# Six-row fills, bias lines by TensorE, an earlier load of K and x, and gates one half round earlier in a gated cross-attention and expert kernel

## The edit

**Six-row fills.** Rows ROW0 = 5 to 10 of the 16 rows d now hold the three parts of both halves. For slots used a second time (quads 4 to 7) zeros and bias are moved as six rows, and max rows always as six; before, all were 16. `zerosb` and `bias_line` lie on 128 partitions, and a fill reads rows eight apart. `max_part` and `max_rows` keep 48 columns or rows, so that `max_part` needs no zeros.

**Who issues.** ScalarE issues the zeros and the bias of slot 1 and the max rows of pairs 0 to 2 (ACT_MAX = 3); SyncE issues all product rows.

**Bias lines.** All eight lines are placed by TensorE and copied by ScalarE (`LINE_AT`). `place` is filled with zeros by ScalarE and gets its ones by one GpSimd operation.

**Loads.** x and K of batch 3 are loaded ahead of pair 0. In the loop, K and V of a batch and x of the next are loaded together behind the product rows of even rounds. V of samples 0 to 11 comes in three loads.

**Order of small work.** Fills of ones and zeros move between engines; pair 3's steps move to round 0's second half; the moments of batch 3 move ahead of the loop.

**Round 16.** The exponential of group 0's gates is issued at (16, 0, 3) instead of (16, 1, 0). The attention sum of pair 13 moves from (17, 0, 0) and (17, 0, 1) to (16, 1, 3), ahead of the last gate steps. The residuals of groups 3 to 7 move from GpSimd to VectorE. The mask of group 1 moves behind the first sum of experts of group 0.

```diff
-    LINES = 2
+    FILLED = 2 * PARTS
+    ROW0 = DH - PARTS
+    BAND = 88
+        ACT_MAX = 3
+        LINE_AT = {(0, 0, 2): 2, (0, 1, 2): 3, (1, 0, 1): 4, (1, 1, 0): 5, (1, 1, 3): 6, (2, 0, 1): 7}
+        def every(t, r, Q):
+            d0, d1 = (0, ROWS) if Q < SLOTS else (ROW0, ROW0 + FILLED)
+            return t[STEP * d0 + r:STEP * (d1 - 1) + r + 1:STEP], [d1 - d0, HP, 512]
+        def clear_max(queue, Q):
+            if Q >= SLOTS:
+                queue.wait_ge(s_sc2, 4 * CH * (Q - SLOTS + 1))
+            else:
+                queue.wait_ge(s_ones[Q], FILLS[Q])
+            dst, shape = every(stack, MAX_ROW, Q)
+            queue.dma_start(dst[:, Q % SLOTS, :, 0:512], every(zerosb, 0, Q)[0][:, None, :].to_broadcast(shape)
+                            ).then_inc(s_stack[2 * Q % len(s_stack)], 16)
+        def bias_to_stack(queue, Q):
+            queue.wait_ge(s_line, Q + 1)
+            dst, shape = every(stack, BIAS_ROW, Q)
+            line = every(bias_line, 0, Q)[0]
+            queue.dma_start(dst[:, Q % SLOTS, :, 512:1024],
+                            line[:, None, 512 * Q:512 * Q + 512].to_broadcast(shape)
+                            ).then_inc(s_stack[2 * Q % len(s_stack)], 16)
+        def max_to_stack(queue, p):
+            queue.wait_ge(s_mTc, p + 1)
+            c0, at = 256 * (p % 2), STEP * ROW0 + MAX_ROW
+            queue.dma_start(stack[at:at + STEP * (FILLED - 1) + 1:STEP, (p // 2) % SLOTS, :, c0:c0 + 256],
+                            max_rows[:, p % 2, :]).then_inc(s_maxrow[p % 4], 16)
...
             load_x(2)
             load_k(2)
+            load_x(3)
+            load_k(3)
             pair_to_stack(0, 0)
...
             for q in range(PAIRS + 1):
-                if q // 2 + 4 < len(BATCHES) and q % 2 == 0:
-                    load_kv(q // 2 + 4)
-                if q // 2 + 5 < len(BATCHES) and q % 2 == 1:
-                    load_x(q // 2 + 5)
                 if q + 3 < PAIRS:
                     if (q + 3) % 2 == 0:
-                        clear_max((q + 3) // 2)
-                        bias_to_stack((q + 3) // 2)
+                        clear_max(sp, (q + 3) // 2)
+                        bias_to_stack(sp, (q + 3) // 2)
                     pair_to_stack(q + 3, 0)
-                if 0 <= q - 1 < PAIRS:
-                    max_to_stack(q - 1)
+                if ACT_MAX <= q - 1 < PAIRS:
+                    max_to_stack(sp, q - 1)
                 if q + 3 < PAIRS:
                     pair_to_stack(q + 3, 1)
                     pair_to_stack(q + 3, 2)
+                if q // 2 + 4 < len(BATCHES) and q % 2 == 0:
+                    load_kv(q // 2 + 4)
+                if q // 2 + 5 < len(BATCHES) and q % 2 == 0:
+                    load_x(q // 2 + 5)
+                if q in (1, 2):
+                    load_v(4 * q, 4 * q + 4)
...
-                        mm = pe.matmul(bank[4 + 2 * Q][0:ROWS, j * 128:(j + 1) * 128],
-                                       place[:, 4 * Q + j, i * ROWS:(i + 1) * ROWS], bias_part[:, i, :],
-                                       start=(i == 0), stop=(i == PARTS - 1))
+                        at = BAND * (4 * Q + j) + 16 - DH * i
+                        mm = pe.matmul(bank[4 + 2 * (Q % 2)][:, j * 128:(j + 1) * 128], place[:, at:at + 128],
+                                       bias_part[:, i, :], start=(i == 0), stop=(i == PARTS - 1))
...
+                        if (i, c) == (0, 3) and 0 <= q - 1 < PAIRS:
+                            copy_max(q - 1)
+                            if q - 1 < ACT_MAX:
+                                max_to_stack(act, q - 1)
+                        if (q, i, c) in LINE_AT:
+                            copy_line(LINE_AT[q, i, c])
...
-                        if at == (0, 1, 0):
+                        if at == (0, 0, 3):
                             gate_exp(0)
...
+                if k == 0 and g >= 3:
+                    dve.wait_ge(s_norm, NNORM * 2 * (g + 1))
+                    dve.tensor_tensor(X[:, GT * g:GT * (g + 1), :], X[:, GT * g:GT * (g + 1), :],
+                                      KV[:, GT * g:GT * (g + 1), 0:D], ALU.add).then_inc(s_xadd, 1)
...
-                        if (i, c) in ((0, 0), (0, 1)) and 0 <= q - 4 < PAIRS:
+                        if (i, c) in ((0, 0), (0, 1)) and 0 <= q - 4 < PAIRS and q != PAIRS + 1:
                             add_attention(q - 4, c)
...
                         if at == (0, 1, 3):
+                            add_attention(PAIRS - 3, 0)
+                            add_attention(PAIRS - 3, 1)
                             gates_pick(1)
                             gates_end(0)
...
-                if g + 1 < GROUPS:
+                if g >= 1 and g + 1 < GROUPS:
                     mask_u(g + 1)
                 sum_experts(g, 0)
+                if g == 0:
+                    mask_u(1)
                 sum_experts(g, 1)
```

216 lines of the change are left out of this document (82 added, 134 removed).

## The program it belongs to

```python
x = x + tanh(g_xattn[0]) * xattn(ctx, layernorm(x), b, seq_len)
#   logits = einsum(q * 8**-0.5, k) + b ; logits += -1e12 where key >= seq_len ; softmax ; @ v
x = x + tanh(g_ffn[0]) * ffn(layernorm(x), ...)
#   gates: softmax of hidden @ gate_w.T + gate_b, top 2 of 8, gate = count * sum(top values)
#   expert e: relu(hidden @ wi.T + bi + (hidden @ A_e.T) @ B_e.T) @ wo.T + bo
```

## The kernel as it stood

| | us |
|---|---|
| median of 3 runs | 291.06 |
| the profiled execution | 289.78 |
| its span | 288.0 |
| TensorE busy | 248.4 (86%) |
| VectorE busy | 214.1 (74%) |
| GpSimd busy | 172.7 (60%) |
| ScalarE busy | 154.8 (54%) |

### Its profile

How to read it: one execution, slowest core, us unless ns; L and a number is a source line. 1 busy time by engine, 2 the same in 40 slices (tenths; PEclk the granted TensorE clock), 3 DMA queues, 4 the chain that set the end, 5 groups by cost and what they waited for, 6 DMA issues and landing times.

```text
span 288.0 us, 8011 instructions
## 1 busy us (share of the span) xinstructions
PE 248.4 (86%) x2958; PEld 185.5 (64%) x2958; DVE 214.1 (74%) x617; ACT 154.8 (54%) x307; POOL 172.7 (60%) x315
## 2 busy tenths in 40 slices
PE   0745757999989899798995999999999999999895
PEld 0523435666656566465663766989898989898765
DVE  4748866899989899797938489867676767676432
ACT  3853515888878789788676264151515151514130
POOL 7997774597868697568796605745454540404020
PEclk9999999999999999999999599999999999999999
DMA  5499999787898987770000000010101010101011
GB/s 146 90 212 199 245 207 214 155 204 152 204 188 205 186 178 133 148 146 11 13 3 9 2 1 2 0 38 2 36 2 36 0 40 0 36 2 36 0 39 36
DMA packets 51597, 25.63 MB, mean 89 GB/s; under 512 B 8128, under 2 KB 51432, under 8 KB 51560
## 3 DMA queue, kind: packets, MB, share of 16 engines
q1 hardware_dynamic: 49728, 24.53, 40.2%
q10 hardware_dynamic: 1832, 0.60, 1.0%
HBM read 7.25 MB, written 2.10 MB: 32 GB/s over the span
## 4 chain that ended last, share of the span: by engine, by line
PE 55%; DVE 20%; POOL 12%; issue 8%; DMA 2%; ACT 1%; ACTq 1%; SPq 0%; POOLq 0%; DVEq 0%
PE bank L1095 21%; DVE negmax L1296 10%; PE bank_max L1130 10%; PE bank L1005 6%; PE bank L1037 4%; PE bank L1072 3%; PE bank L1088 2%; POOL xhat L556 2%; PE bank L1048 2%; PE bank L1011 2%; POOL part L580 2%; DMA X<-in_x_dram 2%; DVE rest L1255 1%; POOL stack L649 1%; POOL KV L622 1%
## 5 line engine op out<-in xcount | busy, mean ns | idle before, releaser
L1296 DVE TENSOR_REDUCE negmax<-bank 128x4 f32<-128x512 f32 x128 | 82.7, 676 | 13.6 <-PE bank L1005 13.2
L807 ACT ACTIVATE probs<-bank 128x512 f32<-128x512 f32 x128 | 72.1, 604 | 27.3 <-PE bank L1011 27.1
L1005 PE MATMUL bank<-stack 64*128 64x128 bf16 x512 | 52.8, 235 | 18.0 <-DVE negmax L1296 8.2
L1005 PEld LDWEIGHTS bank<-stack 64*128 64x128 bf16 x512 | 32.3, 101 | 40.8 <-DVE negmax L1296 21.5
L1095 PE MATMUL bank<-u_part,b_part 128*128 128x512 f32 x192 | 51.8, 398 | 0.1
L1011 PE MATMUL bank<-stack 64*128 64x128 bf16 x512 | 49.3, 225 | 0.4 <-ACT probs L807 0.2
L847 ACT ACTIVATE h<-bank,bi_col 128x512 f32<-128x512 f32 x32 | 22.0, 688 | 48.1 <-PE bank L1095 48.1
L1037 PE MATMUL bank<-probs,vpad 128*32 128x128 f32 x1024 | 43.4, 288 | 0.7 <-issue 0.7
L627 POOL TENSOR_TENSOR x_part<-KV,x_part 128x512 fp32r<-128x512 f32 x8 | 10.3, 1291 | 55.7 <-ACT x_part L829 55.7
L1419 DVE SCALAR_TENSOR_TENSOR hsum<-bank,nbi_col,h 128x512 f32<-128x512 f32 x32 | 23.9, 748 | 23.5 <-PE bank L1095 23.5
L1095 PEld LDWEIGHTS bank<-u_part,b_part 128*128 128x128 f32 x192 | 35.5, 189 | 8.1 <-ACT h L847 0.5
(11 more groups left out here) (133 smaller groups left out, 387.5 us busy)
## 6 DMA issues: line engine op xcount, KB each, us to landing
stack<-part SPq DMA_DIRECT2D x92, 128.0 KB, 3.9
KV<-in_ctx_dram SPq DMA_DIRECT2D x6, 512.0 KB, 6.0
X<-in_x_dram SPq DMA_DIRECT2D x7, 256.0 KB, 5.5
out_dram<-res SPq DMA_DIRECT2D x7, 256.0 KB, 2.3
stack<-zerosb SPq DMA_DIRECT2D x8, 128.0 KB, 4.2
stack<-bias_line SPq DMA_DIRECT2D x8, 128.0 KB, 4.3
stack<-max_rows SPq DMA_DIRECT2D x16, 64.0 KB, 4.2
KV<-in_ctx_dram SPq DMA_DIRECT2D x3, 256.0 KB, 6.0
```

The source lines that it names most:

```text
L807: act.activation(probs[:, i % 4, :], sc2[i % 2][:, :], ACT.Exp).then_inc(s_exp, 1)
L1005: mm = pe.matmul(sc1[i % 2][:, j * 128:(j + 1) * 128], stack[at, s, h0 + 2 * j, q0:q0 + 128], stack[at, s, h0 + 2 * j, 512 + q0:640 + q0], ...
L1296: dve.tensor_reduce(negmax[:, p % 2, n % 2, 8 * (u // 2) + u % 2:8 * (u // 2) + u % 2 + 7:2], bank_cols(sc1[i % 2]), AX.X, ALU.max, negate ...
```

## Forecast, written ahead of the run

TensorE and VectorE were taken to bound the steady rounds, with the ramp and the passage at round 16 loose. Gains of 6.0 + 0 + 5.3 = 11.3 us took 291.06 to 279.8 us, range 273.5 to 286.

## Measured

Run time went down by 3.6%.

The changed kernel takes 280.91 us (median of 4 runs, 279.48 to 281.70) against 291.38 us for the kernel before (4 runs, 289.95 to 291.87): ratio 0.964, 95% interval 0.959 to 0.970. Its profiled execution took 281.37 us with a span of 279.6, 8.4 us less than the span before. The forecast was 279.8. Of the four runs the two with a mean granted clock of 1.00 took 279.48 and 280.46, those with 0.994 and 0.988 took 281.70 and 281.37; the profiled execution is the last of these.

A forecast was written before the change was run, and what follows sets the result against it.

The forecast's parts named there:

- First scores: Ramp: first scores at 17.3 instead of 18.61, 1.3 us earlier, between 0 (batch 3 loads hold pair 0) and 2.5.
- Round 0: Ramp: TensorE needs 9.5 us against 10.35 and the round ends at 26.8, 2.1 us earlier.
- round 1: Ramp: 9.8 us of TensorE work at the low clock, about 9 showing, or 7 at the high clock; before, 8.0.
- the +0.4 bound: Ramp: the larger stationary operand (128 columns for 16) may cost up to 0.4 us more per bias line; 1.44 taken.
- rival (a): Ramp stays slow: clock not up before the second scores, or ScalarE's work spread by waits; gain 2.9, 282.9 us, chance 0.19.
- The max rows of pair 0: Round 2: ScalarE issues them right behind its copy, so TensorE's 4.38 us wait until 44.46 goes.
- Steady rounds: Rounds after the ramp: +1.2 and −1.2 cancel to 0, between 6 us lost and 2.9 gained.
- the wait of pair 5: Before 82.09: 1.23 us for late max rows, to go because a K and V load now comes behind the round's rows.
- loads at one place cost 1.2: Steady rounds: K, V and X together stand ahead of odd rounds' clear, bias and max rows; booked as −1.2 us.
- rival (c): Fill relief real on all engines, clock rises early: ramp 8, steady 2.9, passage 5.3; 274.9 us, chance 0.11.
- The passage: Round 16: the 2.97 us stop goes and the low clock behind it costs 2.7 less; 5.3 net, bounds 3.0 to 6.0.
- Given back: Passage: residuals 3 to 7 become five VectorE additions of about 0.7 us, of which 0.4 us reach TensorE.

The follow-up runs named there:

- e2_max_by_sync: The changed kernel with ACT_MAX = 0, so SyncE instead of ScalarE issues the max rows of pairs 0 to 2; 281.68 us.
- e4_loads_apart: The changed kernel with K and V loaded at the head of even rounds and X at the head of odd rounds, ahead of fills and stack rows; 280.57 us.
- e6_residuals_gpsimd: The changed kernel with the residuals of groups 3 to 7 back on GpSimd, the other round 16 edits kept; 279.87 us.
- c7_stats6_later: The changed kernel with residual and statistics of group 6 moved from round 18 into group 0 of the last loop, group 7's into group 1; 277.59 us.
- c9_stats_and_loads: The kernel of c7_stats6_later with the weights' loads spread over rounds 3 to 11 of SyncE; 278.81 us.

## Afterwards

### Why the prediction was right, and where its steps were not

The time is 280.9 for a forecast of 279.8, but part of that is luck. By its terms the forecast took 11.3 us off the span, and 8.4 came: 1.0 less in the ramp, 2.5 less at the passage and behind it, 0.2 lost in the last stage, against 0.8 gained in the steady rounds. The medians differ by 10.5, since the profiled execution of the kernel before lies 1.6 us under its median of 291.38 and that of the changed kernel 0.5 over its own. The shape (ramp, little in the rounds, passage) came as told. The steps:

- **First scores.** 2.5 us earlier for 1.3. The loads of batch 3 ahead of pair 0 held nothing: it is the upper end of the stated 0 to 2.5.
- **Round 0** ended at 24.6 for 26.8, **round 1** took 9.7 us for 9. The lines took 1.45 us with 128 columns in the stationary operand as with 16: the +0.4 bound wasn't needed. The step that failed is the clock: I expected the level to rise in round 1 once TensorE was busy without a pause. It was busy and the level stayed low until about 45, and filling TensorE's gaps from 3.6 us on changed nothing. That is half of rival (a). Its price of 3.1 us didn't come, since the earlier first scores and the shorter round 0 paid for most of it: the second scores start at 39.08 for 39.5, at the low level. From there to the remainder of round 3 it is 8.84 us and not 7.4, because the level was low until about 45; that is where the 1.0 us is missing (the ramp gained 5.0 for 6.0).
- **The max rows of pair 0** did what was forecast, the 4.38 us are gone; that ScalarE has to issue them for it fell with `e2_max_by_sync`.
- **Steady rounds.** 0 was forecast and −0.8 came, as −1.46 up to the last remainder and +0.68 behind it. Of the 1.46, 1.23 is the wait of pair 5, which was forecast to go, but not for the reason given: with the loads back at their old places (`e4_loads_apart`) it doesn't return. What ended it stays open. That loads at one place cost 1.2 fell with the same run, and the wait of pair 10 went as well, which only rival (c) had. What I missed is the queue at rounds 11 and 12: pair 11 waits 1.83 us in its place, behind issues for the weights and a stack row that SyncE has ahead of its max rows.
- **The passage.** 2.97 + 2.7 = 5.7 were forecast ahead of what is given back, and 5.6 came by the mechanism told: exponential and sum earlier, no stop, a clock of 1.00. The low level had cost its 7.9 us from 158.30 to 166.18 (the working says "about 165.5", which would be 7.2); the same work takes 5.24 us now (149.55 to 154.79), for 5.2 forecast. The 2.15 us of VectorE that I put on moving the residuals are worth 0.75 to TensorE (`e6_residuals_gpsimd`), since the early sum alone comes before TensorE.
- **Given back.** 0.4 was forecast and 2.8 came: the term that was mis-sized, and the largest error of the sum. What was forecast of the additions themselves held: the mask of group 1 paid for two of them (1.32 for 1.44 us), and the last one shows as 0.43 us before `out_weights(0)` where the clock stays. What I had put at nothing is the rest of VectorE's chain up to `hsum(0, 0)`: TensorE already stood 0.69 us for it before, so all that the chain grew by would show. `veps` moved beside GpSimd's `x_low` and took 1.02 us more, the stop grew to 1.84 us, and behind it the clock fell, 1.1 us.
- **Last stage.** 105.4 forecast, 105.6 measured.

By the lock between two-input VectorE operations and GpSimd, from the Trainium skill, SBUF — State Buffer ("SBUF: two separate sides"), I had priced the residuals on VectorE as held by a normalisation, 4.5 us of gain in the passage for 5.3. Those ahead of group 0 took 0.68 and 0.69 us, as GpSimd was idle, finished or began after them, so no run shows a normalisation holding one. Beside a two-input step of GpSimd one was longer: in `c7_stats6_later` the residual at 165.61 took 1.18 us beside one (165.20 to 166.24), 0.5 us more than alone.

But `veps`, an operation with one tensor as input, was held for 1.0 us by `x_low`, and the form of the rule that I used leaves it free. The same section of the Trainium skill names the two-port mode of VectorE beside two inputs as a case of the lock. The hold of `veps` to the end of `x_low` (166.00 and 165.97) fits that; that `veps` ran in this mode no run here shows.

### What to carry to other kernels

When work moves to another engine, add up that engine's whole chain to the next place where the bottleneck waits for it, with the steps that come to stand beside another engine's by the move: a wait that is there already, however short, means that nothing on that chain is free. Before a DMA is moved, look for the waits that count it, not only for the readers of its tile. And price a change of the queue by what is then late next; in a full queue one late item takes the place of another.

### What the runs showed of the hardware

TensorE's matmuls kept the durations of the lower level (1.2 GHz) from 16 to beyond 42 us, though it was busy nearly throughout (22.28 of 24.00 us from 16 to 40) and the rows show a granted clock of 1.00; the rise to the higher (2.4 GHz) came between 42.68 and 45.70. The same stop of 1.84 us was followed by the low level in some kernels and not in others (15.4 and 14.4 us for the same stretch). After one stop of 2.69 us (`e2_max_by_sync`, before 120.30) and one of 2.29 us (`c7_stats6_later`, before 120.22) the level stayed, after one of 1.58 us (`c9_stats_and_loads`, before 85.45) it fell: the length of a stop alone doesn't tell. And 12 matmuls with a stationary operand of 16 columns and of 128 take 1.44 and 1.45 us.
